# Adding the causal mask to the maxima in 64-row halves instead of over all 128 rows

## The chip, the cores and the metric

The kernel runs on one core of one Trainium2 chip. The metric is the device time of one execution in microseconds (us), the median of several runs. The profile is one execution seen by the hardware profiler; its times are us from the start of its span.

## The reference, cut to what matters

A two-layer decoder on 16 sequences of 256 tokens and 256 features. Two of its attentions are causal: the first (differential self attention, 32 query heads of 16 features, 8 key heads) and the last (cross attention, 16 heads).

```python
# layer 0, self attention
scores = jnp.einsum('bhqd,bhkd->bhqk', q, k) / math.sqrt(HD)
scores = jnp.where(causal, scores, -jnp.inf)
aw = jax.nn.softmax(scores, axis=-1)
...
# layer 1, cross attention
sm = jnp.einsum('nlhd,nshd->nlhs', q, k) / math.sqrt(D)
sm = jnp.where(causal_mask[None, :, None, :], -jnp.inf, sm)
sm = jax.nn.softmax(sm, axis=-1)
```

Between them stand another cross attention without a mask, a mixture of experts and a state-space layer; a feed-forward layer ends the whole.

## The kernel before, in words

The program is a chain of stages: self attention, cross attention, experts, state space, causal cross attention, feed forward. `cross_attention` is called twice, once with `causal` false and once true. The order of work on each engine is written out by hand, and semaphores order the engines against one another. Each stage takes one batch (sequence) per turn of its loop, with the parts of several batches interleaved.

An attention needs the maximum of each row of scores before the exponential. So the scores are computed twice. `max_scores` computes them with queries on the partitions, two heads at a time: head `ab` = 0 has its 48 rows of features at partition 0, head `ab` = 1 at partition 64 (`HALF`), and each writes its own bank, `max_ps[i % 2][:, ab, :]`. For the queries 0 to 127 keys 0 to 127 are wanted, for the queries 128 to 255 all 256 keys, so each head's bank holds 128 columns at 0 and 256 columns at 256. The two blocks on the diagonal (columns 0 to 127 and 384 to 511) are then masked: a product of the identity (`identb`, bf16) with the mask (`mask[:, 1]`, bf16, -1e30 where the key is after the query) adds the mask to what stands in the bank. VectorE (`take_max`, L1415 and L1416) reduces both blocks. `transpose_max` (L1142, L481) turns the maxima, ScalarE keeps them and a DMA puts them into `q_stack` as a 49th row, so that `scores` (L1180, L522) gives scores less the maximum. ScalarE takes the exponential (L1278), GpSimd sets the masked probabilities to zero (L1494), and `weighted` (L1205, L547) multiplies by the values, in four strips of 32 output columns.

TensorE's own order is in `body`. In the self attention a batch has `PAIRS` = 16 slots. Slot `i` runs `scores` of one pair of heads, `max_scores` of another, and then one more piece: in odd slots `weighted`; in slots 2, 6, 10 and 14 a product by weights at once (`output_2`, `project_q`, `project_v`, `output_1`; the helper's lines L79 to L81); in slots 0, 4, 8 and 12 first `transpose_max` (then `transpose_x`, `project_q`, `project_k`, nothing). In slot 0 `max_scores` waits for the sorted keys (`k_sorted`) that GpSimd makes at the end of slot 15 (L1525). The causal attention has 8 slots: `transpose_max` and a projection after 0 and 4, `weighted` after 1, 3 and 7, a product by weights at once after 2 and 6, and `transpose_x` and `weighted` after 5. The cross attention without a mask runs the same `body` without the mask products. Batches at both ends are written out straight (`batches`, with `peel_head` and `peel_tail`); those between run in a loop of two batches.

The constants are loaded once, by `Lasting.load_constants` (L140 to L142) on SyncE's queue, and TensorE's first product waits for all of them.

Of the kernel before, what the change touches and what calls it, by code (L numbers as in the profile page):

```python
# [20 lines left out]
BF16 = mybir.dt.bfloat16  # L21
# [3 lines left out]
P = 128  # L25
# [11 lines left out]
class Step:  # L37
# [3 lines left out]
    def __init__(self, j, c, count=B):  # L41
        self.j, self.c, self.count = j, c, count
# [38 lines left out]
    return pe.matmul(out, a[1], b[0], start=False, stop=stop, **kw)  # L81


class Memory:


# [37 lines left out]
class Lasting:  # L124


    def __init__(self, nc, stack, a):
        m = Memory(nc, stack, "lasting")
        self.a = a
        self.ident = m.sb("ident", [P, P])  # L130
        self.identb = m.sb("identb", [P, P], BF16)
        self.mask = m.sb("mask", [P, 2, P], BF16)
        self.ones = m.sb("ones", [P, 2, 32])
        self.y_out = [m.sb(f"y_out{i}", [P, QT, D]) for i in range(2)]

        self.stored = {stage: m.sems(f"stored_{stage}_") for stage in ("self", "cross", "moee", "ssm", "causal")}
        self.tables_there = m.sem("tables_there")
# [109 lines left out]
def cross_attention(nc, stage, x_in, x_out, ctx_t, biases, has_qkv_bias, causal, place_ahead, there, lasting, before,  # L247
# [12 lines left out]
    with ExitStack() as stack:  # L260
        m = Memory(nc, stack, stage)
        w_hi = m.sb("w_hi", [P, 4, KT, D], F32R)
        w_lo = m.sb("w_lo", [P, 4, KT, D], F32R)
        ident, identb, mask, ones = lasting.ident, lasting.identb, lasting.mask, lasting.ones
# [35 lines left out]
        max_ps = [m.ps(f"max_ps{i}", (P, 2, 512)) for i in range(2)]  # L300
# [38 lines left out]
        def place(i):  # L339

            tile, par, a = i // 4, (i % 4) // 2, i % 2
            return tile, par, a, 4 * tile + 2 * a + par
# [64 lines left out]
        def _(pe):  # L407
# [76 lines left out]
            def max_scores(st, i):  # L484

                p, (tile, par, a, col) = st.parity(1), place(i)
                if i % 4 == 0:
                    pe.wait_ge(stacked[tile][p], (st.nth(1) + 1) * 2 * 16)
                n = st.at(1) * PAIRS + i
                if i >= 2 or st.has(0):  # L490
                    pe.wait_ge(max_kept, n - 1)
                if i == 1 and st.has(0):
                    pe.wait_ge(maxT_kept, 2 * st.done(0))
                if i == 5:
                    pe.wait_ge(maxT_kept, 2 * st.at(1) + 1)
                for q in range(QT):
                    keys = P if causal and q == 0 else S
                    for ab in range(2):
                        at = slice(ab * HALF, ab * HALF + TERMS)
                        last = pe.matmul(max_ps[i % 2][:, ab, q * S:q * S + keys],  # L500
                                         q_stack[p][at, col, q * P:(q + 1) * P], k_stack[p][at, col, 0:keys],
                                         start=not causal or q == 0, stop=True, skip_group_check=True)
                if causal:
                    for ab in range(2):
                        diagonal = max_ps[i % 2][:, ab, :].rearrange("p (j t) -> p j t", t=P)[:, 0::3, :]
                        last = pe.matmul(diagonal, identb[:], mask[:, 1, :].unsqueeze(1).broadcast_to([P, 2, P]),
                                         start=False, stop=True, skip_group_check=True)
                last.then_inc(max_done, 1)

            def scores(st, i):  # L510
# [42 lines left out]
            def body(st):  # L553
                for i in range(PAIRS):
                    if st.has(0):
                        scores(st, i)
                    if st.has(1):
                        max_scores(st, i)
                    if i == 0 and st.has(0):
                        transpose_max(st, 0, 1)  # L560
                    if i == 4 and st.has(1):
                        transpose_max(st, 1, 0)
                    if i == 5 and st.has(3):
                        transpose_x(st)
                    if i == 1 and st.has(-1):
                        weighted(st, -1, 3)
                    if i in (3, 5, 7) and st.has(0):
                        weighted(st, 0, i // 2 - 1)
                    if i == 0 and st.has(1):
                        project_v(st)  # L570
                    if i == 2 and st.has(-2):
                        output(st)
                    if st.has(3):
                        if i == 4:
                            project_k(st)
                        if i == 6:
                            project_q(st)
# [298 lines left out]
def self_attention(nc, stage, x_in, x_out, weights, w_out, lambdas, coef_parts, lambda_init, lasting, aside, ahead):  # L876
# [12 lines left out]
    with ExitStack() as stack:  # L889
        m = Memory(nc, stack, stage)  # L890
# [11 lines left out]
        ident, identb, mask, ones = lasting.ident, lasting.identb, lasting.mask, lasting.ones  # L902
# [39 lines left out]
        max_ps = [m.ps(f"max_ps{i}", (P, 2, 512)) for i in range(2)]  # L942
# [37 lines left out]
        def place(i):  # L980

            tile, par, a = i // 4, (i % 4) // 2, i % 2
            return tile, par, a, 2 * a + par

        def rows_of(ab, n):
            return slice(ab * HALF, ab * HALF + n)
# [77 lines left out]
        def _(pe):  # L1064
# [80 lines left out]
            def max_scores(st, i):  # L1145

                p, (tile, par, a, c) = st.parity(1), place(i)
                if i == 0:
                    pe.wait_ge(k_sorted, st.done(1))
                if i % 4 == 0:  # L1150
                    pe.wait_ge(q_sorted[tile], st.done(1))
                n = st.at(1) * PAIRS + i
                if i >= 2 or st.has(0):
                    pe.wait_ge(max_kept, n - 1)
                if i % 4 == 1 and (i > 1 or st.has(0)):
                    pe.wait_ge(maxT_kept, st.at(1) * TILES + tile)
                for q in range(QT):
                    for ab in range(2):
                        rows = rows_of(ab, TERMS)
                        last = pe.matmul(max_ps[i % 2][:, ab, q * S:q * S + (q + 1) * P],  # L1160
                                         q_stack[rows, 4 * tile + c, q * P:(q + 1) * P],
                                         k_stack[p][rows, tile, 0:(q + 1) * P],
                                         start=q == 0, stop=True, skip_group_check=True)
                for ab in range(2):
                    diagonal = max_ps[i % 2][:, ab, :].rearrange("p (j t) -> p j t", t=P)[:, 0::3, :]
                    last = pe.matmul(diagonal, identb[:], mask[:, 1, :].unsqueeze(1).broadcast_to([P, 2, P]),  # L1166
                                     start=False, stop=True, skip_group_check=True)
                last.then_inc(max_done, 1)

            def scores(st, d, i):  # L1170
# [40 lines left out]
            def body(st):  # L1211
                for i in range(PAIRS):
                    d, pair = now(st, i)
                    if st.has(d):
                        scores(st, d, pair)
                    if st.has(1):
                        max_scores(st, i)
                    if i == 0 and st.has(0):
                        transpose_max(st, 0, 3)
                    if i in (4, 8, 12) and st.has(1):  # L1220
                        transpose_max(st, 1, i // 4 - 1)
                    if i in (1, 3, 5, 7, 9) and st.has(0):
                        weighted(st, 0, i // 2 + 3)
                    if i in (11, 13, 15) and st.has(1):
                        weighted(st, 1, i // 2 - 5)
                    if st.has(3):
                        if i == 0:
                            transpose_x(st)
                        if i in (4, 6):
                            project_q(st, i // 2 - 2)  # L1230
                        if i == 8:
                            project_k(st)
                        if i == 10:
                            project_v(st)
                    if i == 2 and st.has(-1):
                        output_2(st)
                    if i == 14 and st.has(0):
                        output_1(st)
# [2311 lines left out]
def layout(inputs):  # L3550
# [14 lines left out]
    i = np.arange(P)  # L3565
    a = {}
# [1 line left out]
    a["ctx_t"] = g["ctx_1024"].transpose(0, 2, 1)  # L3568
    a["zeros"] = np.zeros((P, ROUTED * TILE // B * D // P), np.float32)
    a["ident"] = np.eye(P, dtype=np.float32)  # L3570
    a["identb"] = np.eye(P).astype(mybir.dt.np(BF16))
    masked = np.where(i[:, None] > i[None, :], MASKED, 0.0)
    a["mask"] = np.stack([masked, masked.T], 1).astype(mybir.dt.np(BF16))
    a["ones"] = np.broadcast_to(np.repeat(np.eye(2), HD, axis=1), (P, 2, 2 * HD)).astype(np.float32)
    upto = (i[:, None] <= i[None, :]).astype(np.float32)
    one = np.ones((P, P), np.float32)
# [75 lines left out]
```

## Time and profile before

| what | value |
|---|---|
| median of 3 runs | 2770.53 us |
| lowest and highest run | 2765.45 and 2774.43 us |
| span of the profiled execution | 2765.9 us |
| TensorE busy (products) | 2451.4 us, 89% |
| VectorE, GpSimd, ScalarE busy | 1928.7, 1560.7, 1439.0 us |
| self attention | about 10 to 700 us of the span |
| cross attention without mask | about 750 to 1080 us |
| causal cross attention | about 2160 to 2490 us |

The profiled execution's own time is its span, 2765.9 us; it lies beside the lowest of the three runs. The page's busy shares are means over stages with different limits; the table of busy times by stretch gives them for one stage. In a timeline a row is a run of like instructions of one engine: its start, the time from its start to the end of its last instruction, engine, line, operation, the tiles written and read, rows times columns of the weights, rows by columns of the data, type and count. Products are pipelined, so two rows overlap, and what a product really costs TensorE is the distance from its start to the next start. PEld is the loading of weights into TensorE, beside the running products.

### The profile page before, as it was taken

The numbers are of one execution on the slowest core, as the hardware profiler recorded it, in microseconds if no ns is written. First come the engines' busy times: TensorE is split into PE (matmuls) and PEld (weight loads), VectorE is DVE, ScalarE is ACT, GpSimd is POOL, SyncE is SP. The second block draws the span as 40 slices with busy tenths as digits, with TensorE's granted clock in tenths as the row PEclk, the third lists the DMA queues.
The fourth block names the chain that finished last, engine by engine and source line by source line (L and its number), as shares of the span: only waits on it lengthen the run. The fifth ranks groups of instructions, "written<-read, shape, count | busy, mean of one in ns | idle before, by whom it ended". The sixth has DMA issues, their size and how long they took to land. (4 is left out here: it accounts for less than half of the span.)

```text
span 2765.9 us, 66315 instructions
## 1 busy us (share of the span) xinstructions
PE 2451.4 (89%) x24760; PEld 2025.2 (73%) x24760; DVE 1928.7 (70%) x3095; ACT 1439.0 (52%) x2255; POOL 1560.7 (56%) x1873
## 2 busy tenths in 40 slices
PE   5999999999589998898999994888896799997998
PEld 4676666676466665898999993677775577765998
DVE  2567666677367786364888885999985377775776
ACT  2565565565356665433665663656563355553333
POOL 3666565666345543056666664777765477764443
PEclk9999999999799999899999997999997899998999
DMA  8565555562477873024666663111000877761111
GB/s 200 124 152 138 130 146 117 144 146 68 122 193 203 208 193 93 31 89 160 217 230 221 216 217 118 37 39 47 24 13 29 238 192 207 209 146 35 58 57 50
DMA packets 228039, 363.48 MB, mean 131 GB/s; under 512 B 52848, under 2 KB 157168, under 8 KB 220272
## 3 DMA queue, kind: packets, MB, share of 16 engines
q1 hardware_dynamic: 207248, 281.28, 38.9%
q0 software_dynamic: 17376, 78.13, 8.0%
q8 instruction: 153, 2.51, 0.4%
q10 hardware_dynamic: 3200, 1.05, 0.2%
q14 instruction: 62, 0.51, 0.1%
HBM read 231.68 MB, written 133.69 MB: 132 GB/s over the span
## 5 line engine op out<-in xcount | busy, mean ns | idle before, releaser
L1278 ACT ACTIVATE self_probs<-self_score_ps 128x768 f32<-128x768 f32 x256 | 207.7, 811 | 218.7 <-PE self_score_ps L1180 215.7
L1494 POOL TENSOR_SCALAR_AFFINE_SELECT self_probs<-self_probs 128x512 f32<-128x512 f32 x256 | 167.7, 656 | 217.6 <-ACT self_probs L1278 217.4
L1415 DVE TENSOR_REDUCE self_neg_max<-self_max_ps 128x2 f32<-128x256 f32 x256 | 108.2, 422 | 227.1 <-PE self_max_ps L1166 223.6
L722 DVE TENSOR_REDUCE cross_neg_max<-cross_max_ps 128x4 f32<-128x1024 f32 x128 | 155.9, 1222 | 70.6 <-PE cross_max_ps L500 69.6
L632 ACT ACTIVATE cross_probs<-cross_score_ps 128x1024 f32<-128x1024 f32 x128 | 131.1, 1024 | 92.9 <-PE cross_score_ps L522 92.8
L1416 DVE TENSOR_REDUCE self_neg_max<-self_max_ps 128x2 f32<-128x512 f32 x256 | 174.5, 682 | 0.0
L2206 POOL TENSOR_TENSOR moee_h_lo<-moee_h,moee_h_hi 128x512 fp32r<-128x512 f32 x78 | 112.0, 1436 | 93.0 <-ACT moee_h_hi L1943 92.3
L3501 POOL TENSOR_TENSOR ffn_g_lo<-ffn_g_full,ffn_g_hi 128x512 fp32r<-128x512 f32 x64 | 82.2, 1284 | 129.4 <-ACT ffn_g_hi L3387 117.0
L1943 ACT ACTIVATE moee_h_hi<-moee_h 128x512 fp32r<-128x512 f32 x110 | 69.5, 632 | 164.2 <-DVE moee_h L2109 158.7
L632 ACT ACTIVATE causal_probs<-causal_score_ps 128x768 f32<-128x768 f32 x128 | 103.9, 811 | 95.0 <-PE causal_score_ps L522 94.9
L1180 PE MATMUL self_score_ps<-self_q_stack,self_k_stack 49*128 49x128 f32 (+1 forms) x1024 | 131.3, 336 | 24.7 <-issue 10.3
L79 PE MATMUL moee_g_ps<-moee_x_hi,moee_in_hi 128*128 128x256 f32 x440 | 132.2, 300 | 11.1 <-DVE moee_x_lo L2096 6.9
L1180 PEld LDWEIGHTS self_score_ps<-self_q_stack,self_k_stack 49*128 49x128 f32 x1024 | 79.0, 191 | 73.6 <-issue 40.0
L2109 DVE TENSOR_TENSOR moee_h<-moee_u_ps,moee_silu 128x512 f32<-128x512 f32 x110 | 75.6, 687 | 81.2 <-PE moee_u_ps L81 77.0
L1160 PE MATMUL self_max_ps<-self_k_stack,self_q_stack 48*128 48x128 f32 (+1 forms) x1024 | 108.2, 291 | 23.0 <-POOL self_k_stack L1525 22.0
L815 POOL TENSOR_SCALAR_AFFINE_SELECT causal_probs<-causal_probs 128x512 f32<-128x512 f32 x128 | 85.0, 664 | 75.7 <-ACT causal_probs L632 71.8
L79 PE MATMUL moee_y_ps<-moee_out_hi,moee_h_hi 128*128 128x256 f32 x440 | 125.3, 285 | 1.5 <-DVE moee_out_lo L2061 1.5
L81 PE MATMUL moee_g_ps<-moee_x_hi,moee_in_lo 128*128 128x256 f32 x440 | 126.4, 287 | 0.0
L80 PE MATMUL moee_g_ps<-moee_x_lo,moee_in_hi 128*128 128x256 f32 x440 | 126.3, 287 | 0.0
L2149 POOL DMA_INDIRECT x_tiles<-kept_x,moek_slot x64 | 65.8, 1029 | 106.7 <-issue 103.0
L79 PE MATMUL moee_u_ps<-moee_x_hi,moee_in_hi 128*128 128x256 f32 x440 | 125.5, 285 | 0.0
L81 PE MATMUL moee_u_ps<-moee_x_hi,moee_in_lo 128*128 128x256 f32 x440 | 125.0, 284 | 0.0
(500 smaller groups left out, 9667.4 us busy)
## 6 DMA issues: line engine op xcount, KB each, us to landing
self_q<-self_q_split SPq DMA_DIRECT2D x48, 512.0 KB, 3.2
self_q_raw<-self_q SPq DMA_DIRECT2D x32, 768.0 KB, 7.9
cross_stacks<-cross_qk SPq DMA_DIRECT2D x64, 384.0 KB, 6.6
causal_stacks<-causal_qk SPq DMA_DIRECT2D x64, 384.0 KB, 6.6
moe_y_tiles<-lasting_y_out SPq DMA_DIRECT2D x55, 256.0 KB, 2.5
mid<-lasting_y_out SPq DMA_DIRECT2D x48, 256.0 KB, 2.2
x_tiles<-zeros SPq DMA_DIRECT2D x16, 624.0 KB, 4.5
moee_xT<-x_tiles SPq DMA_DIRECT2D x39, 256.0 KB, 7.1
```

The lines of the kernel that those rows point to most:

```text
L79: pe.matmul(out, a[0], b[0], start=start, stop=False, **kw)
L80: pe.matmul(out, a[0], b[1], start=False, stop=False, **kw)
L81: return pe.matmul(out, a[1], b[0], start=False, stop=stop, **kw)
L632: nc.scalar.activation(probs[i // 2][:, a, :, lo:], score_ps[:, :, lo:], ACT.Exp, scale=HD ** -0.5).then_inc(prob_ready, 1)
L722: last = dve.tensor_reduce(neg_max[p][:, tile, :, col % 4, :], bank[:].rearrange("p a (q k) -> p a q k", q=QT), AX.X, ALU.max, negate=True)
L1160: last = pe.matmul(max_ps[i % 2][:, ab, q * S:q * S + (q + 1) * P], q_stack[rows, 4 * tile + c, q * P:(q + 1) * P], k_stack[p][rows, tile, ...
L1180: last = pe.matmul(score_ps[:, ab, j * S + k * P:(j + 1) * S], k_stack[p][rows, tile, k * P:(k + 1) * P], q_stack[rows, 4 * tile + c, k * P:],
L1278: nc.scalar.activation(probs[g % 4][:, a, :, P:], score_ps[:, :, P:], ACT.Exp, scale=HD ** -0.5).then_inc(prob_ready, 1)
L1415: dve.tensor_reduce(neg_max[:, tile, :, c, 0:1], bank[:, :, 0:P], AX.X, ALU.max, negate=True)
L1416: dve.tensor_reduce(neg_max[:, tile, :, c, 1:2], bank[:, :, S:2 * S], AX.X, ALU.max, negate=True).then_inc(max_kept, 1)
L1494: pool.affine_select(diagonal, diagonal, [[0, 2], [0, 2], [1, P]], ALU.is_ge, zero, base=0, channel_multiplier=-1).then_inc(prob_masked, 1)
L2206: pool.tensor_tensor(h_lo[p][f][:].rearrange("p j s -> p (j s)"), h[f][:], h_hi[p][f][:].bitcast(F32).rearrange("p j s -> p (j s)"), ALU.s ...
```

## The change

`identb` and `mask` are kept twice on the chip: index 0 as they are, index 1 with their rows exchanged by 64. `mask` had two versions before too, of which index 1 was used; its size stays, `identb` doubles. A helper `mask_half` adds the mask of one head with a product of that head's own 64 rows. It is called twice per head. Step 0 adds the mask of the 64 queries that stand on these rows, step 1 that of the other 64, from the exchanged copies. For queries 64 to 127 of a block the keys 0 to 63 are never masked, so there only the upper 64 columns of each diagonal block are added (128 columns in all), for queries 0 to 63 all 128 (256 in all). Two products of 128 rows become four of 64 rows, in the order head 0 with 256 columns, head 1 with 128, head 0 with 128, head 1 with 256. Both causal attentions use it.

```diff
+def mask_half(pe, bank, identb, mask, ab, step):
+
+    rows, first = slice(ab * P // 2, (ab + 1) * P // 2), (ab ^ step) * P // 2
+    diagonal = bank.rearrange("p (j t) -> p j t", t=P)[:, 0::3, first:]
+    return pe.matmul(diagonal, identb[rows, step, :],
+                     mask[rows, step, first:].unsqueeze(1).broadcast_to([P // 2, 2, P - first]),
+                     start=False, stop=True, skip_group_check=True)
...
-        self.identb = m.sb("identb", [P, P], BF16)
+        self.identb = m.sb("identb", [P, 2, P], BF16)
...
-                for ab in range(2):
-                    diagonal = max_ps[i % 2][:, ab, :].rearrange("p (j t) -> p j t", t=P)[:, 0::3, :]
-                    last = pe.matmul(diagonal, identb[:], mask[:, 1, :].unsqueeze(1).broadcast_to([P, 2, P]),
-                                     start=False, stop=True, skip_group_check=True)
+                for step in range(2):
+                    for ab in range(2):
+                        last = mask_half(pe, max_ps[i % 2][:, ab, :], identb, mask, ab, step)
                 last.then_inc(max_done, 1)
...
-    a["identb"] = np.eye(P).astype(mybir.dt.np(BF16))
+    turned = lambda rows: np.stack([rows, np.roll(rows, P // 2, 0)], 1).astype(mybir.dt.np(BF16))
+    a["identb"] = turned(np.eye(P))
     masked = np.where(i[:, None] > i[None, :], MASKED, 0.0)
-    a["mask"] = np.stack([masked, masked.T], 1).astype(mybir.dt.np(BF16))
+    a["mask"] = turned(masked.T)
```

The same replacement stands in the causal branch of `cross_attention`.

## Rows read from the trace of the kernel before

**Rows 1.** Page: busy time, share and instructions of engines; DMA total.
```profile
PE 2451.4 (89%) x24760; PEld 2025.2 (73%) x24760; DVE 1928.7 (70%) x3095; ACT 1439.0 (52%) x2255; POOL 1560.7 (56%) x1873
...
DMA packets 228039, 363.48 MB, mean 131 GB/s; under 512 B 52848, under 2 KB 157168, under 8 KB 220272
```

**Rows 2.** Busy by stretch: stretch, length, engines' busy us, clock, DMA: self, causal.
```profile
85.00:624.00 539.00, 508.93 (x6556) 372.82 (x6552) 364.24 (x646) 319.30 (x483) 334.65 (x431) 0.96 0.58 137
...
2160.00:2490.00 330.00, 315.91 (x3986) 235.96 (x3986) 226.98 (x434) 185.59 (x332) 229.36 (x342) 0.98 0.75 192
```

**Rows 3.** Waits of PE, 85 to 624 us: total us, times, longest.
```profile
PE self_max_ps L1160 <- POOL self_k_stack L1525: 13.1, 10, 1.4
PE self_score_ps L1180 <- issue: 10.3, 3, 3.6
PE self_score_ps L1180 <- ACT self_probs L1278: 4.1, 14, 0.4
```

**Rows 4.** Timeline of PE, self attention, a slot with weighted sums: start, us, instructions.
```profile
316.80 0.39 PE L1160 MATMUL self_max_ps<-self_k_stack,self_q_stack 48*128 48x128 f32 x4
317.13 0.39 PE L1166 MATMUL self_max_ps<-lasting_mask,lasting_identb 128*128 128x256 bf16 x2
317.45 0.86 PE L1205 MATMUL self_out_ps<-self_probs,self_v_pad 128*32 128x256 f32 x16
```

**Rows 5.** Timeline of PE, cross attention without mask, a slot with weighted sums.
```profile
902.48 0.39 PE L500 MATMUL cross_max_ps<-cross_stacks 48*128 48x256 f32 x4
902.80 0.64 PE L547 MATMUL cross_out_ps<-cross_probs,cross_v_pad 128*32 128x256 f32 x8
```

**Rows 6.** Timeline of PE, self attention, a slot with a projection.
```profile
310.16 0.40 PE L1160 MATMUL self_max_ps<-self_k_stack,self_q_stack 48*128 48x128 f32 x4
...
310.84 0.28 PE L80 MATMUL self_misc<-self_x_lo,self_w_hi 128*128 128x256 f32 x1
```

**Rows 7.** Timeline of PE, cross attention without mask, a slot with a projection.
```profile
900.19 0.40 PE L500 MATMUL cross_max_ps<-cross_stacks 48*128 48x256 f32 x4
900.52 0.38 PE L79 MATMUL cross_misc<-cross_w_hi,cross_o_hi 128*128 128x256 f32 x1
900.74 0.28 PE L80 MATMUL cross_misc<-cross_w_lo,cross_o_hi 128*128 128x256 f32 x1
```

**Rows 8.** Timeline of PE, self attention, a slot with transposed maxima.
```profile
315.00 0.39 PE L1160 MATMUL self_max_ps<-self_k_stack,self_q_stack 48*128 48x128 f32 x4
315.32 0.39 PE L1166 MATMUL self_max_ps<-lasting_mask,lasting_identb 128*128 128x256 bf16 x2
315.55 0.27 PE L1142 MATMUL self_max_ps<-lasting_ident,self_neg_max 128*16 128x128 f32 x1
315.58 0.36 PE L79 MATMUL self_misc<-self_x_hi,self_w_hi 128*128 128x256 f32 x1
315.78 0.28 PE L80 MATMUL self_misc<-self_x_lo,self_w_hi 128*128 128x256 f32 x1
```

**Rows 9.** Timeline of weight loads, the same slot.
```profile
315.66 0.19 PEld L80 LDWEIGHTS self_misc<-self_x_lo,self_w_hi 128*128 128x128 f32 x1
```

**Rows 10.** Timeline of PE, cross attention without mask, a slot with transposed maxima.
```profile
905.97 0.40 PE L500 MATMUL cross_max_ps<-cross_stacks 48*128 48x256 f32 x4
...
906.53 0.28 PE L80 MATMUL cross_misc<-cross_c_lo,cross_w_hi 128*128 128x256 f32 x1
```

**Rows 11.** Waits of weight loads, causal attention, 2190 to 2460 us.
```profile
PEld causal_score_ps L522 <- DMA causal_stacks<-causal_max_row: 5.5, 9, 1.5
PEld causal_misc L416 <- issue: 4.1, 13, 0.4
```

**Rows 12.** Timeline of PE, the first product, with its wait in brackets.
```profile
10.37 0.48 PE L1076 MATMUL self_misc<-lasting_ident,self_x_tok 128*128 128x128 f32 x1 [10.37 <-DMA lasting_ones<-ones]
```

**Rows 13.** Busy by stretch, slot 1 of two batches; the clock follows the five engines.
```profile
131.20:133.60 2.40, 2.40 (x45) 1.52 (x44) 1.90 (x4) 1.30 (x2) 1.66 (x4) 1.00 0.36 72
211.00:214.90 3.90, 3.90 (x45) 2.02 (x44) 2.33 (x5) 1.33 (x3) 3.00 (x4) 0.60 0.71 124
```

More of the change, by code:

```diff
@@ L1163, in max_scores @@
                                          start=q == 0, stop=True, skip_group_check=True)
[L1164 to L1167, printed above, removed]
+                for step in range(2):
+                    for ab in range(2):
+                        last = mask_half(pe, max_ps[i % 2][:, ab, :], identb, mask, ab, step)
                 last.then_inc(max_done, 1)
```

## The prediction, made before the changed kernel was run

> **What bounds the kernel now.** I read the page first: TensorE is the busiest engine of the whole program, with VectorE far behind it [rows 1]. The change touches two stages only, the causal self attention and the last, causal cross attention, so the table by stage comes next: in the stretch of thirteen regular self batches TensorE is busy 509 of 539 us, in the causal stage 316 of 330 us [rows 2]. An instruction taken off TensorE there counts, unless TensorE then only waits longer. The table of waits says where it does: ten times for the sorted keys from GpSimd, 13.1 us together; three times 3.4 us with no releaser (the three back edges of the loop); fourteen short waits for the exponentials [rows 3]. These are the few places that swallow what is won or lost ahead of them. In all other slots TensorE goes from one product to the next with nothing in between but changes of how the array is used; that is what the timelines show.
>
> **How a slot reads.** Self attention runs 16 slots per batch, each: scores, maxima, mask, then one more piece. The maxima are four products of 48 rows, two heads side by side on rows 0 and 64. Then come the two mask products over all 128 rows, then the extra piece. In a slot that ends in the weighted sums the maxima start at 316.80, the mask at 317.13 and the weighted sums at 317.45: 0.65 us from maxima to weighted sums [rows 4]. The unmasked cross attention has the same slot without a mask: 902.48 to 902.80, 0.32 us [rows 5]. So the mask costs 0.33 us, though two products of 256 columns need only about 0.22. That 0.22 comes from a slot where full-array work follows the mask: mask at 315.32, transpose at 315.55, 0.23 us for both, 0.01 of it the first weight load that nothing covers [rows 8]. The other 0.1 us is the turn from 64-row halves to the full array: the last maxima product has to run out before the first mask load is taken, and the turn to the four column strips of the weighted sums is paid again afterwards.
>
> **The change part by part.** Removed per slot: two products of 128 rows by 256 columns and their loads. Added: four products of 64 rows, 256 and 128 columns, then 128 and 256, each with a load. If the halves run side by side as the maxima do, that is two steps of 256 columns. The trace of before has no 64-row bf16 product, so I bound a step: 0.11 us, a bf16 mask product whose successor's load is hidden [rows 8], to 0.12 us, the pace of products that wait for fp32 loads (L79 to L80, 315.66 to 315.78 between a load and its use) [rows 8, 9]. The mask is then S = 0.22 to 0.24 us, and there is no turn between maxima and mask. I take 0.225, nearest to the bf16 row, since the load is bf16 here too. What follows the mask now decides:
>
> (a) *Weighted sums follow* (8 of 16 slots). Before 0.65 us from maxima to weighted sums [rows 4]; after, the unmasked slot plus S: 0.32 + 0.225 = 0.545. Gain 0.105 us (0.09 to 0.11). One turn is saved.
>
> (b) *A projection follows at once* (slots 2, 6, 10, 14). Before, the turn to the full array stood before the mask, whose bf16 load is short, and the projection's first fp32 load was hidden behind the mask: maxima at 310.16, second product (L80) at 310.84, 0.68 us [rows 6]. Unmasked: 900.19 to 900.74, 0.55 us, because the first fp32 load after the turn is bare: 0.22 us from L79 to L80 [rows 7]. After: 0.55 + 0.225 = 0.775. Loss 0.095 us (0.09 to 0.11). The cover that is gone is the mask itself.
>
> (c) *The transpose of the maxima follows* (slots 0, 4, 8, 12). Before 315.00 to 315.78, 0.78 us up to L80 [rows 8]; unmasked 905.97 to 906.53, 0.56 us [rows 10]; after 0.785. Nothing (0 to -0.02): its 16-column load is short, so the turn bares little.
>
> Self sum. Slot 12 waits for an exponential anyway (one of the fourteen waits of rows 3), and the weighted sums of slot 15 are followed by the wait for the sorted keys [rows 3], which hangs on slot 15's scores, not on its mask; both swallow what happens there. That leaves 7 gains and 4 losses in a regular batch: 7 x 0.105 - 4 x 0.095 = 0.355 us, times 13 batches = 4.6 us. The three back edges have no such wait after slot 15: 3 x 0.105 = 0.3. The last two batches, where slots without a projection wait for exponentials, I put at 6 gains and 2 losses each: 0.9. Self: 5.8 us. With S = 0.24: 7 x 0.09 - 4 x 0.11 - 3 x 0.02 = 0.13 a batch, 2.6 us in all; with S = 0.22: 7 us.
>
> Causal stage: eight slots, weighted sums after slots 1, 3 and 7, projections after 2 and 6, the maxima's transpose after 0 and 4. Slot 5's transposes of x wait in 13 batches, 4.1 us together, and nine times TensorE waits for the row of maxima before slot 4 [rows 11], a chain that starts in slot 0. So slots 1 to 3 mostly count for nothing, slot 5 for nothing, and slots 6 and 7 cancel. In the four batches without that wait 2 x 0.105 - 0.095 = 0.1. Total 0.5 us (0 to 1).
>
> The rest costs nothing measurable. The constant `identb` grows from 32 to 64 KB; the first product waits for the constants behind it until 10.37 us [rows 12]. At the mean rate of the run, 131 GB/s [rows 1], 32 KB are 0.25 us, taken once; I count 0.1. Two more products and loads per slot on TensorE's queue: nothing waits on the queue itself. VectorE gets its maxima 0.1 us sooner in every slot, but the table of waits has none of TensorE for VectorE in this stretch, so that buys nothing. No wait is added, no other queue is passed.
>
> Sum: 5.8 + 0.5 - 0.1, about 6 us less. On the profiled execution that is 2765.9 to 2760 us. That execution lies at the low end of the three runs (median 2770.5), so against the median I say 2764.5 us.
>
> **A rule weighed.** Product follows product in steps of 0.11 to 0.12 us, and the load of L80 starts at 315.66, while L79 of 315.58 (0.36 us) is still running in the same 128 rows [rows 8, 9]. The Trainium skill, page "TensorE: Matmul & The Clock Gate", part 3 "What overlaps and what doesn't", says that a weight load overlaps a running matmul only where their row groups differ; by that the second mask step could not load under the first, and S would grow. The trace disagrees. The turn that I count is in its page "TensorEngine Tiling (Array Packing)", "Key Properties": a change of tiling mode drains the engine; the gap of 0.1 us here agrees.
>
> **Rivals.** *The halves don't run side by side* (slower). All four products in sequence are 768 columns, S = 0.33. Then (a) gains 0.65 - 0.65 = 0, (b) loses 0.55 + 0.33 - 0.68 = 0.20, (c) 0.56 + 0.33 - 0.78 = 0.11. A batch loses 4 x 0.20 + 3 x 0.11 = 1.13 us, 13 batches 14.7, the last two 1; the causal stage about 0.5 a batch, 6.5. Slower by 22 us: 2792. It decides from the S where 7(0.65 - 0.32 - S) = 4(S + 0.55 - 0.68) + 3(S + 0.56 - 0.78), that is 3.49 = 14 S, S = 0.25. So 0.01 us more than my upper bound turns the sign. Against it: the 48-row products go in pairs in every slot, and the rows of maxima to mask hold four of them in 0.33 us with a turn included [rows 4]. *The turn stays* between the fp32 maxima and the bf16 mask, so that the change does not do what it says: S = 0.225 + 0.1 and the same price, 2790. Against it: the bf16 mask turns to the fp32 transpose with no gap [rows 8]. *The clock.* TensorE runs a stretch at half clock after some of the waits for the keys: after one such wait slot 1 ran at a granted clock of 0.60 and took 3.9 us, after another at 1.00 and 2.4 us [rows 13]. The wait grows by 0.1 us and its moment shifts. Two or three such stretches more or fewer are 3 to 4 us, so the time could come out at 2758, or at 2770, which is no change.
>
> **How the numbers follow.** My forecast holds with 0.70: 3 to 7 us less, widened by the clock and by the spread of the runs (9 us over three) to 2759 to 2771. The two slower rivals have 0.12 together, the clock with 2758 has 0.10, and 0.08 goes to no change at 2770, the gains swallowed by waits. A measurement of this kernel tells 0.3%, 8.3 us, from no change. The forecast lies inside that, with a quarter of its own cases beyond: faster 0.70 x 0.24 + 0.08 = 0.25; slower 0.13; same 0.62. The range leaves the slow end of the rivals out: 2757 to 2777.
>
> **What would show it.** In the changed profile, in a weighted slot: maxima to weighted sums 0.55 us instead of 0.65, mask starting 0.23 us after the maxima's start instead of 0.33, four mask products in two pairs. In a projection slot: L80 at 0.77 to 0.78 instead of 0.68 us, with 0.22 from L79 to L80. With the transpose: unchanged 0.78. The wait for the keys grows by 0.1 us. A second pair that starts more than 0.12 us after the first, or four mask products one after the other, would make the prediction wrong; so would a count of half-clock stretches that changes by more than three.

## The result, and the profile after

The changed kernel takes 2760.98 us (median of seven runs, 2750.05 to 2762.41), the kernel before, run beside it, 2770.59 us (seven runs, 2765.45 to 2777.71). Taken pair by pair the ratio is 0.9948, with a 95% interval of 0.9928 to 0.9967: about 14 us less, 9 to 20. That is clear of no change, where the prediction called no measurable change likeliest. The profiled execution has a span of 2759.3 us.

The page of after shows TensorE busy 18 us less than in [rows 1], in spite of 768 more products, two more in each of 256 self slots and 128 causal slots:

```profile
PE 2433.1 (88%) x25528; PEld 2026.7 (73%) x25528; DVE 1932.2 (70%) x3095; ACT 1434.9 (52%) x2255; POOL 1558.9 (56%) x1873
```

The timeline of TensorE in self attention, after (columns as in [rows 4]): first a slot with weighted sums, then one with a projection, then one with the transposed maxima. L1168 are the maxima, L88 is the new mask, L1212 the weighted sums, L1150 the transpose.

```profile
315.83 0.40 PE L1168 MATMUL self_max_ps<-self_k_stack,self_q_stack 48*128 48x128 f32 x4
316.07 0.34 PE L88 MATMUL self_max_ps<-lasting_mask,lasting_identb 64*128 64x256 bf16 x4
316.35 0.86 PE L1212 MATMUL self_out_ps<-self_probs,self_v_pad 128*32 128x256 f32 x16
...
318.12 0.40 PE L1168 MATMUL self_max_ps<-self_k_stack,self_q_stack 48*128 48x128 f32 x4
318.36 0.34 PE L88 MATMUL self_max_ps<-lasting_mask,lasting_identb 64*128 64x256 bf16 x4
318.62 0.39 PE L79 MATMUL self_misc<-self_wo_hi,self_o_hi 128*128 128x256 f32 x1
318.85 0.28 PE L80 MATMUL self_misc<-self_wo_lo,self_o_hi 128*128 128x256 f32 x1
```

```profile
305.70 0.40 PE L1168 MATMUL self_max_ps<-self_k_stack,self_q_stack 48*128 48x128 f32 x4
305.94 0.34 PE L88 MATMUL self_max_ps<-lasting_mask,lasting_identb 64*128 64x256 bf16 x4
306.21 0.28 PE L1150 MATMUL self_max_ps<-lasting_ident,self_neg_max 128*16 128x128 f32 x1
...
306.45 0.28 PE L80 MATMUL self_misc<-self_x_lo,self_w_hi 128*128 128x256 f32 x1
```

Against [rows 4]: the mask starts 0.24 us after the maxima instead of 0.33, so the turn to the full array is gone, and the weighted sums start 0.52 us after the maxima instead of 0.65. Against [rows 6]: 0.73 us to L80 instead of 0.68. Against [rows 8]: 0.75 instead of 0.78.

One slot is one reading. The next table has the medians over all self slots of a kind that ran at full clock in the trace, from the start of the first maxima product, in ns. The last four rows are experiments of the next section.

| kernel | to weighted sums | to L80, projection | to L80, transpose |
|---|---|---|---|
| before | 647 | 676 | 787 |
| predicted for after | 545 | 775 | 785 |
| after | 507 | 731 | 745 |
| all four products 256 wide | 560 | 785 | 798 |
| one half 512 columns, the other 256 | 558 | 776 | 790 |
| full mask where a projection follows | 508 | 677 | 745 |
| no mask | 325 | 556 | 561 |

The waits of TensorE in self attention, after, 85 to 600 us (total us, times, longest):

```profile
PE self_max_ps L1168 <- POOL self_k_stack L1532: 12.9, 9, 1.5
PE self_score_ps L1187 <- issue: 9.8, 3, 3.6
PE self_score_ps L1187 <- ACT self_probs L1285: 5.3, 15, 0.5
```

They are those of [rows 3]: one wait for the keys is 1.43 us long in the mean instead of 1.31. No new wait has come.

How long a stage is, is read from the first and the last start of one kind of product in it (after the colon: shortest, median and longest in ns; then the two starts in us). Before, then after: self attention, cross attention without a mask, causal cross attention, experts.

```profile
L1160 PE MATMUL self_max_ps<-self_k_stack,self_q_stack x1024: 219/325/523, 46.8 to 693.4; 48*128 48x128 f32 x86, 48*128 48x256 f32 x85
...
L500 PE MATMUL cross_max_ps<-cross_stacks x512: 272/278/579, 756.0 to 1076.0; 48*128 48x256 f32 x171
...
L79 PE MATMUL moee_g_ps<-moee_x_hi,moee_in_hi x440: 280/283/562, 1123.1 to 1663.1; 128*128 128x256 f32 x147
...
L500 PE MATMUL causal_max_ps<-causal_stacks x512: 219/324/519, 2166.2 to 2482.0; 48*128 48x256 f32 x86, 48*128 48x128 f32 x85
```

```profile
L1168 PE MATMUL self_max_ps<-self_k_stack,self_q_stack x1024: 219/325/523, 47.2 to 674.2; 48*128 48x128 f32 x86, 48*128 48x256 f32 x85
...
L509 PE MATMUL cross_max_ps<-cross_stacks x512: 272/278/581, 735.8 to 1062.7; 48*128 48x256 f32 x171
...
L79 PE MATMUL moee_g_ps<-moee_x_hi,moee_in_hi x440: 278/283/562, 1109.8 to 1659.4; 128*128 128x256 f32 x147
...
L509 PE MATMUL causal_max_ps<-causal_stacks x512: 219/324/523, 2161.2 to 2475.4; 48*128 48x256 f32 x86, 48*128 48x128 f32 x85
```

Self attention is 646.6 us long before and 627.0 after, 19.6 less; the causal stage 315.8 and 314.2. Two stages whose code is the same are longer in this profile: cross attention without a mask 320.0 and 326.9, the experts 540.0 and 549.6. So the two spans differ by 6.6 us only. The experts' 540.0 belongs to that one execution of the kernel before: in the eight profiles below the same distance is 545.8 to 554.3. The 7 us of cross attention come back in some kernels and not in others (last section).

### The profile page after: what moved, and what is told of

It reads as the page before. It is cut to its first block and busy times, and to the rows that moved or that the text cites. A ratio compares the mean times of both kernels' runs of the same rounds, so it can differ in the third digit from the quotient of the medians.

```text
span 2759.3 us, 67851 instructions
## 1 busy us (share of the span) xinstructions
PE 2433.1 (88%) x25528; PEld 2026.7 (73%) x25528; DVE 1932.2 (70%) x3095; ACT 1434.9 (52%) x2255; POOL 1558.9 (56%) x1873
## 5 line engine op out<-in xcount | busy, mean ns | idle before, releaser
L2116 DVE TENSOR_TENSOR moee_h<-moee_u_ps,moee_silu 128x512 f32<-128x512 f32 x110 | 75.5, 686 | 98.0 <-PE moee_u_ps L81 43.6
L79 PE MATMUL moee_g_ps<-moee_x_hi,moee_in_hi 128*128 128x256 f32 x440 | 131.9, 300 | 12.9 <-DVE moee_x_lo L2103 6.9
L1168 PE MATMUL self_max_ps<-self_k_stack,self_q_stack 48*128 48x128 f32 (+1 forms) x1024 | 108.6, 291 | 24.4 <-POOL self_k_stack L1532 22.5
L79 PE MATMUL moee_u_ps<-moee_x_hi,moee_in_hi 128*128 128x256 f32 x440 | 126.3, 287 | 3.5 <-issue 3.3
L80 PE MATMUL moee_u_ps<-moee_x_lo,moee_in_hi 128*128 128x256 f32 x440 | 125.6, 285 | 1.8 <-issue 1.8
L79 PE MATMUL moee_y_ps<-moee_out_hi,moee_h_hi 128*128 128x256 f32 x440 | 125.1, 284 | 1.5 <-DVE moee_out_lo L2068 1.5
L80 PE MATMUL moee_g_ps<-moee_x_lo,moee_in_hi 128*128 128x256 f32 x440 | 125.7, 286 | 0.5 <-issue 0.5
```

Of the source, the lines that this page charges most:

```text
L79: pe.matmul(out, a[0], b[0], start=start, stop=False, **kw)
L80: pe.matmul(out, a[0], b[1], start=False, stop=False, **kw)
```

## The experiments

The expectations set three explanations against each other. A: each head's half of TensorE works through its own mask products without regard to the other half, so the longer half counts, 384 columns. B: the halves go in pairs, as the prediction took it, two steps of the wider product, 256 columns each. C: what was gained beyond the sum of the prediction comes from waits and from the stretches of half clock, not from the slots. The ratios are to runs of the kernel before on the same chip: again, wide, mixed and nomask share one set (median 2780.49 us), lopsided and the three kernels with the earlier sorting another (2772.54 us).

What A rests on is one slot of after, looked at in narrow windows. First the products that run between 309.70 and 310.02 us, then those that still run between 310.27 and 310.30, last the mask product that still runs at 310.325:

```profile
309.74 0.40 PE L1168 MATMUL self_max_ps<-self_k_stack,self_q_stack 48*128 48x128 f32 x4
309.98 0.28 PE L88 MATMUL self_max_ps<-lasting_mask,lasting_identb 64*128 64x256 bf16 x2
```

```profile
310.06 0.27 PE L88 MATMUL self_max_ps<-lasting_mask,lasting_identb 64*128 64x256 bf16 x2
310.26 0.33 PE L79 MATMUL self_misc<-self_w_hi,self_x_hi 128*128 128x128 f32 x1
```

```profile
310.06 0.27 PE L88 MATMUL self_max_ps<-lasting_mask,lasting_identb 64*128 64x256 bf16 x1
```

The second pair starts 0.08 us after the first, and the projection 0.28 us after the mask's start. 128 columns cost 0.053 us (wide, below), so 256 cost 0.107, and with steps of 256 the second pair could not start before 310.09. The last row names the product that starts so early: it is 256 columns wide, the second product of head 1, whose first has only 128. The starts of all 243 self slots of after that ran at full clock say the same. In the median a half goes on 68 ns after the start of its 128-column product and 121 ns after that of its 256-column product, and in every one of these slots the fourth product in the program's order starts before the third.

**again**: the changed kernel once more, unaltered.

> The changed kernel once more, beside the kernel before. Its first profile: maxima to weighted sums 0.52 us (0.65 before), maxima to L80 of a projection 0.73 (0.68 before), with the maxima's transpose 0.74 (0.78 before); self attention 694 us from first to last product (713 before), but the unchanged cross attention 380 (373) and the experts 567 (557). Theory A (the two 64-row halves each work through their own mask products, 384 columns a half): the slots again as given, and the self attention shorter by 14 us of them (13 batches of 0.9 us and the ends). What was given back in the cross attention and the experts is chance (stretches at half clock), so this time it has another size or sign. Rival D: the unchanged stages are slower by a mechanism, because they start earlier; then again about +7 and +10 us.

Measured: 2757.92 us, ratio 0.9929 (0.9904 to 0.9953), about 20 us less. The slots have the medians of the first run to 1 ns. The self stage is 623.5 us long (first to last maxima, as above). The result stands: 14 and 20 us less, with intervals that overlap. One part of the expectation missed: it called the longer cross attention of the first run chance, and that stage is again 7 us longer than in before (327.1 us against 320.0). The experts took 546.7 us, in before 540.0.

**wide**: all four mask products 256 columns wide, so each half has 512 columns. Only this line differs from the changed kernel:

```diff
-    rows, first = slice(ab * P // 2, (ab + 1) * P // 2), (ab ^ step) * P // 2
+    rows, first = slice(ab * P // 2, (ab + 1) * P // 2), 0
```

> All four mask products 256 columns wide; the added columns add zero. Theory A (halves work independently, a half's columns count): 512 instead of 384 columns a half, 0.05 us more in every slot: maxima to weighted sums 0.57 us, to L80 of a projection 0.78, with the transpose 0.79; about 14 slots of 0.05 in 13 batches, with the causal stage some 10 us more than the changed kernel, that is about 2767. Theory B (the two steps go in lockstep, each as long as its wider product of 256 columns): nothing changes against the changed kernel, slots and time, 2758 or so.

Measured: 2778.42 us, ratio 0.9997 (0.9983 to 1.001). The timeline of a weighted slot:

```profile
316.06 0.40 PE L1168 MATMUL self_max_ps<-self_k_stack,self_q_stack 48*128 48x128 f32 x4
316.30 0.39 PE L88 MATMUL self_max_ps<-lasting_mask,lasting_identb 64*128 64x256 bf16 x4
316.62 0.42 PE L1212 MATMUL self_out_ps<-self_probs,self_v_pad 128*32 128x256 f32 x4
```

From maxima to weighted sums 0.56 us, in the median 560 ns against 507: 53 ns for 128 columns more in each half, which is 128 columns at 2.4 GHz. In all three kinds of slot it is 53 or 54 ns. Had the halves gone in steps of the wider product, this kernel would have been the changed kernel's equal. It is slower by what A says, and its slots are nearly those of the prediction (545, 775, 785). B falls. Against before, the medians leave wide 7 x 0.087 - 4 x 0.109 - 3 x 0.011 = 0.14 us a batch, 1.8 us in thirteen batches, and the time shows no difference beyond noise: with these 128 columns nearly the whole gain of the change is gone. Against again, wide is 20 us behind, where its expectation said some 10. The columns alone are at most 256 x 0.053 = 13.6 us in self attention and 128 x 0.053 = 6.8 in the causal stage, less where a wait swallows them. The profiles differ by 20.8 us in the self stage, where half clock lasts 79 us instead of 52, and by 4.1 in the causal stage. How much of the 20 us the columns are by themselves isn't shown.

**lopsided**: the first head's two products 256 columns each, the second head's 128 each. The total is that of the changed kernel, 768 columns, the longer half has 512. It leaves part of the second head's mask out.

```diff
-    rows, first = slice(ab * P // 2, (ab + 1) * P // 2), (ab ^ step) * P // 2
+    rows, first = slice(ab * P // 2, (ab + 1) * P // 2), ab * P // 2
```

> The changed kernel with other widths: head 0's two mask products 256 columns wide each, head 1's 128 each; 768 columns in all, as in the changed kernel. Leaves out the mask of the lower 64 keys for the first 64 queries of each block in head 1. Theory A (a half's own columns count, the longer half ends last): as with all four at 256 columns, 0.56 us from maxima to weighted sums, 0.785 to L80 of a projection, 0.80 with the transpose. Rival E (the sum over both halves counts): as in the changed kernel, 0.507, 0.731 and 0.745.

Measured: one run, 2791.11 us, span 2789.4. The weighted slot:

```profile
320.15 0.39 PE L1168 MATMUL self_max_ps<-self_k_stack,self_q_stack 48*128 48x128 f32 x4
320.38 0.39 PE L88 MATMUL self_max_ps<-lasting_mask,lasting_identb 64*128 64x256 bf16 x4
320.70 0.42 PE L1212 MATMUL self_out_ps<-self_probs,self_v_pad 128*32 128x256 f32 x4
```

0.55 us, in the median 558 ns, as with all four wide (560) and not as in the changed kernel (507), though the total of columns is the changed kernel's. So the longer half decides, not the total. (With a projection and with the transpose it is 776 and 790, some 8 ns less than with all four wide: there the 128 columns cost 45 ns instead of 53.) Of the time as a whole a single run says little, and it was above what the slots explain: its self stage (643.8 us) is as long as that of the wide kernel (644.3), and the rest lies in stages whose code is the same, the experts above all (554.3 us).

**mixed**: the full-array mask of before where a projection follows at once (self slots 2, 6, 10, 14, causal slots 2 and 6), the halves elsewhere.

```diff
+                if i in (2, 6, 10, 14):
+                    for ab in range(2):
+                        last = mask_full(pe, max_ps[i % 2][:, ab, :], identb, mask)
+                else:
+                    for step in range(2):
+                        for ab in range(2):
+                            last = mask_half(pe, max_ps[i % 2][:, ab, :], identb, mask, ab, step)
```

> Halves as in the changed kernel, but the mask over all 128 rows where a projection follows at once (slots 2, 6, 10, 14 of the self attention, 2 and 6 of the causal one). If the loss in these slots is the projection's first fp32 weight load laid bare: L80 back at 0.68 us after the maxima instead of 0.73, the other slots as in the changed kernel (0.52, 0.74); 4 x 0.05 us in 13 batches and something in the causal stage, about 3 us less than the changed kernel. Rival: the loss comes from the turn itself, which any order pays; then 0.73 stays and so does the time.

Measured: 2757.25 us, ratio 0.9915 (0.9893 to 0.9937). A projection slot (L96 is the full mask):

```profile
315.33 0.40 PE L1179 MATMUL self_max_ps<-self_k_stack,self_q_stack 48*128 48x128 f32 x4
315.65 0.39 PE L96 MATMUL self_max_ps<-lasting_mask,lasting_identb 128*128 128x256 bf16 x2
315.80 0.36 PE L79 MATMUL self_misc<-self_wo_hi,self_o_hi 128*128 128x256 f32 x1
316.00 0.28 PE L80 MATMUL self_misc<-self_wo_lo,self_o_hi 128*128 128x256 f32 x1
```

0.67 us to L80, as before. In the medians of the 256-column projections the mask starts 90 ns later after the maxima than in the changed kernel (328 and 238 ns), but L79 starts 148 instead of 270 ns behind it, and L80 203 instead of 223 ns behind L79, though this mask has 128 columns more than the longer half. So it matters what the turn stands in front of, and the rival, by which any order pays the same, falls. That the difference is the weight load behind the turn, as the prediction said, fits the loads' own times (0.10 us for one of the bf16 mask, 0.19 for an fp32 one, as in [rows 9]); no run changes the load alone. The median of the other slots is unchanged (508 and 745 ns). In the time, 54 ns in 56 self slots are 3 us; the medians of mixed and again differ by 0.7 us and the intervals overlap, so the time doesn't show it.

**nomask**: no mask on the maxima at all; this part of the computation is left out.

```diff
-                for step in range(2):
-                    for ab in range(2):
-                        last = mask_half(pe, max_ps[i % 2][:, ab, :], identb, mask, ab, step)
```

> Leaves out the mask of the maxima altogether: the maxima are taken over masked keys too. It measures what the mask still costs and whether time taken off TensorE reaches the end. If TensorE stays the bound: slots as in the unmasked cross attention (0.32 us to the weighted sums, 0.55 to L80, 0.56 with the transpose), 7 x 0.20 + 4 x 0.18 + 3 x 0.18 = 2.7 us a batch, 13 batches 35 us, with the ends and the causal stage 40 to 45 less than the changed kernel, about 2715. Rival C: another engine or a wait takes over (the sorted keys, the row of maxima); then less than half of that, 2740 or more.

Measured: 2750.8 us, ratio 0.9898 (0.9876 to 0.9921). The slots are those of the unmasked cross attention [rows 5, 7, 10]: 325, 556 and 561 ns. So the mask now costs 182, 175 and 184 ns in the three kinds of slot, 0.16 us for 384 columns and 0.02 more. By the slots, seven weighted, four with a projection, three with the transpose, a regular batch is 7 x 0.322 + 4 x 0.120 + 3 x 0.226 = 3.41 us shorter than before, 44 us in thirteen batches. Measured are 28. Against again, which has the mask as changed, the slots give 7 x 0.182 + 4 x 0.175 + 3 x 0.184 = 2.53 us a batch, 33 us in thirteen, and measured are 7. The rest is seen in the waits of TensorE, 85 to 600 us:

```profile
PE self_max_ps L1164 <- POOL self_k_stack L1525: 16.0, 10, 1.6
PE self_score_ps L1180 <- issue: 13.7, 3, 5.0
PE self_score_ps L1180 <- ACT self_probs L1278: 8.6, 18, 0.7
PE self_misc L79 <- POOL self_o_lo L1505: 5.3, 13, 0.5
```

43.6 us instead of the 28.0 of after (29.2 in again): GpSimd and ScalarE are late where they were just in time. And TensorE's granted clock falls in that stretch; in the busy times by stretch (columns as in [rows 2]), first without the mask, then after:

```profile
85.00:600.00 515.00, 467.65 (x6199) 354.88 (x6200) 372.73 (x653) 318.52 (x487) 336.41 (x436) 0.94 0.61 144
```

```profile
85.00:600.00 515.00, 485.82 (x6946) 365.98 (x6950) 365.41 (x643) 316.31 (x482) 331.66 (x429) 0.97 0.60 144
```

The half clock in the whole run is 382 us in 43 stretches, against 306 us in 34 (322 us in again). So the rival of this expectation came true, more than 2740 us: of the 33 us that the remaining mask costs in the slots, only 7 come out when it goes. For the change itself the slots give 14 us (next section); of what was measured beyond 14, up to 6 us, the clock may be the cause, which no run here isolates.

**before_early, after_early, mixed_early**: three kernels, before, after and mixed, with the keys sorted one slot earlier.

```diff
-                    if i == 15 and st.has(2):
+                    if i == 14 and st.has(2):
                         sort_k(st)
```

> The kernel before, with GpSimd's sorting of the keys moved from the end of slot 15 to the end of slot 14, nothing else. In slot 0 TensorE waits about 1.6 us for these keys in some ten batches, and part of the stretches at half clock follow that wait (27 us lost to half clock in the self attention of the first profile of before). Theory: the wait goes, slot 0 falls from 3.09 us to about 1.5, some 16 us of wait and a part of the 27 us: 20 to 35 us less than before. Rival: another wait takes its place (the landing of the keys, the row of maxima); then within 5 us.

Measured: 2750.29 us, ratio 0.9921 (0.99 to 0.9941), 22 us less than before. The waits of TensorE (85 to 600 us) are those of [rows 3] without the first:

```profile
PE self_score_ps L1180 <- issue: 10.3, 3, 3.8
PE self_score_ps L1180 <- ACT self_probs L1278: 4.1, 14, 0.3
```

So the wait for the keys was on the path in full: 13.1 us of waits are gone and 22 us of time. Half clock in the whole run is 298 us instead of 318, which may be the rest; that isn't shown.

> The changed kernel with the same move. Theory A with the wait as what swallows slot 15 and feeds the half clock: without it all 8 weighted slots of a batch count: 8 x 0.140 - 4 x 0.054 + 3 x 0.045 = 1.04 us, 13 batches 13.5, with ends and causal stage 15 to 18 us less than the kernel before with the same move. Rival: TensorE, with less to do, only waits more or runs more stretches at half clock; then the difference is under 8 us.

Measured: 2739.74 us, ratio to the kernel before 0.9875 (0.9853 to 0.9897), to before_early 2739.74 / 2750.29 = 0.9962 by the medians, 0.9953 by the two ratios: 10.5 to 13 us less, where 15 to 18 were expected. The runs of each of the two kernels spread over 13 to 14 us, so the time can't tell this from the 14 and 20 us that the change gave with the wait. The slots can say what became of slot 15: from its maxima to the next it is 2.28 us long, in before_early 2.42, so that 0.14 us are gained there, as in the other weighted slots. With the wait in its place (before and after) the same distance is shorter by some 0.015 us only. That is what the prediction said of it: the wait swallows slot 15's gain. What is missing from the expected 15 to 18 is seen in the two profiles: the self stage is 14.7 us shorter and the causal stage 3.4, but cross attention is 9.4 us longer and the experts 6.9.

> The mixed kernel (mask over all 128 rows where a projection follows at once) with the same move: 4 x 0.054 in 13 batches and 1 us in the causal stage, 3 to 4 us less than the changed kernel with the move. Rival: within noise or more, because the clock outweighs it.

Measured: 2731.35 us, ratio 0.9842 (0.9819 to 0.9865), about 44 us less than the kernel before, the fastest of all kernels here. Against after_early it gains 8.4 us by the medians where the projection slots (677 instead of 733 ns to L80, 56 of them) give 3. Its cross attention without a mask lasts 319.5 us, that of after_early 327.7: in these two profiles the rest lies there.

## Why the prediction was wrong

The time lay in the stated range, the size of the change did not come out: about 6 us less were forecast, 14 and 20 were measured. One term failed.

**The mask's time S, the failed step.** The prediction wrote "If the halves run side by side as the maxima do, that is two steps of 256 columns", and took 0.225 us between bounds of 0.22 and 0.24. The diff gives each half one product of 256 and one of 128 columns, in opposite order. Two steps of 256 follow only if a half waits for the other between its products. No row of before has two halves of unequal width: the maxima of the two heads always have the same. So what was taken from them, pairs side by side, held nothing on this point, and the bound from below should have been 384 columns. The rival that was weighed beside it, all four in sequence, lies on the other side. S measured is 0.18 us (the table's after less no mask); with 512 columns in a half it is 0.23, the upper part of the predicted range. Shown by wide and lopsided.

The rule that would have said so stood in the Trainium skill, page "TensorEngine Tiling (Array Packing)", the same section "Key Properties" that the prediction cites for the turn: different tiles load and multiply in parallel and independently. The trace of after agrees: the second pair starts 0.08 us after the first, where steps of 256 columns ask for 0.107. The other rule of the Trainium skill that was weighed, "What overlaps and what doesn't", fails again, as in the row below of after's weight loads: all four, two of them for the same 64 rows, are taken within 0.12 us from 309.98 on, while the first products, also of 309.98, run 0.28 us.

```profile
309.98 0.12 PEld L88 LDWEIGHTS self_max_ps<-lasting_mask,lasting_identb 64*128 64x128 bf16 x4
```

**The sum with S as measured.** The prediction's own form, per regular batch 3.49 - 14 S, gives 0.97 us at S = 0.18, where 0.355 was taken (there with nothing for the transposes). With the medians of the table term by term:

- (a) weighted sums: gain 0.140 us instead of 0.105;
- (b) projection: loss 0.055 instead of 0.095;
- (c) transpose: gain 0.042 instead of nothing.

A batch: 7 x 0.140 - 4 x 0.055 + 3 x 0.042 = 0.89 us, thirteen batches 11.5. Back edges 3 x 0.140 = 0.4, last two batches 2 x (6 x 0.140 - 2 x 0.055) = 1.5, causal stage 4 x (2 x 0.140 - 0.055) = 0.9, less 0.1 for the constant: 14.2 us, where 14 and 20 were measured. So the form of the sum was right; the size of S moved all three terms the same way.

That 14.2 meets 14 is in part luck. The profile itself shows more in the self stage, 19.6 us, and with the causal stage 21; cross attention without a mask, which the sum leaves out, takes 7 back, and the experts took 9.6 us more, against the shortest value of all ten profiles (540.0 in before). Of the 21.1 us that 123 weighted slots (each from its scores to the next) are shorter after than before, 17.1 are 123 x 0.139 and 4 lie in slots of half clock, of which there is 32 us instead of 41 in those slots. That the change caused this part isn't shown: in again it is 25 us, and over the whole self stage half clock lasts 61 us in before, 51 in after and 52 in again, but 79 in wide and in mixed.

**The turn.** Right: it is gone between maxima and mask (0.24 us to the mask instead of 0.33), and it stands after the mask instead. The rival in which it stays would have had the mask start later.

**The bare load.** Right in direction: mixed shows that the loss hangs on what stands behind the turn. The sign that the prediction read it from is weak: L79 to L80 is 0.22 us with nothing ahead (median of after, as in [rows 7]) and 0.20 with the mask ahead (before and mixed), so only 0.02 of the loss lie there; the rest lies between the mask and L79.

**The waits.** Right in self attention: the wait for the keys grew by 0.12 us where 0.1 was said, slot 15 counts for next to nothing (0.015 us), and no new wait came. The causal stage gained 1.6 us in the profile, more than its bounds of 0 to 1 (0.5 said).

**The clock.** The count of half-clock stretches went from 36 to 34, within the three that were allowed. The rival that gave 2758 through the clock names nearly the right time, but the medians of the slots at full clock already give it; a part beyond them stays open.

**The slower rivals.** Both fall with S: they needed more than 0.25 us, it is 0.18. Lopsided, with the same 768 columns in all as the change, excludes that the total counts.

## What to carry to other kernels

A small product that sits between products of another tile shape pays for the turns at its ends beside its columns (0.32 us before, of which 512 columns are 0.21); giving it the shape of the work ahead of it paid here, except where a projection with its longer fp32 load followed at once. With products side by side on separate rows, count the columns of each half by itself and take the longer, and halve the work so that both come out equal; here those 128 columns a slot were nearly the whole gain. Then look which wait the gain runs into: moving the sort by one slot, so that the keys come in time, was worth as much as the change or more (22 us against 14 and 20).

## What the runs showed of the hardware that was not expected

Two 64-row halves don't keep step. The price of 128 columns more in the longer half is 53 to 54 ns in each of the three kinds of slot where the other half has them too (wide), and 45 to 51 where the other half has 256 (lopsided). Nor do products in different halves start in the program's order: in after the fourth starts before the third in all 243 slots at full clock. What that means for a semaphore that hangs on the last product of unequal halves was not tested.

Cross attention without a mask, whose code no kernel here changes, takes two values: from its first to its last maxima 318 to 322 us in before, before_early, wide, mixed and mixed_early, and 326 to 328 us in after, again, after_early, nomask and lopsided. The difference lies mostly in its first 60 us, where half clock lasts longer. The 60 us from the first maxima on, busy times by stretch, in before and then in after:

```profile
756.00:816.00 60.00, 51.83 (x559) 38.11 (x562) 39.13 (x35) 32.36 (x48) 24.58 (x33) 0.93 0.80 197
```

```profile
736.00:796.00 60.00, 53.99 (x511) 39.80 (x511) 35.55 (x32) 29.70 (x44) 22.25 (x31) 0.78 0.72 187
```

The mean granted clock is 0.93 and 0.78 in the two: half clock lasts 8.7 and 26.9 us of the 60, 8 to 14 in the five kernels of the fast side and 22 to 27 in the other five. Why some kernels enter this stage so and others don't stays open: the five on the slow side have no mask product over all 128 rows in the projection slots, but wide has none either and is on the fast side. It is some 7 us, up to half of what the change gains: with the change it came in all three of after, again and after_early, so the gain in time is already less by it. By the profiles it is also why mixed_early beats after_early by more than its slots say.
